# A graph convolution and a top-2 mixture of experts on one core: the first half's rows early with a shorter routing, and fp32 weight products

## The chip, the cores and the metric

One core of a Trainium2 chip runs the whole program. The metric is device time in microseconds (us), the median of repeated executions. The engines are named as in the profile: PE is TensorE's matmul side, PEld its weight loads, DVE is VectorE, ACT is ScalarE, POOL is GpSimd, SP is SyncE, which only issues DMAs here.

## What is computed

The input x has 8 x 1024 rows of 128 values. Two residual blocks follow each other. `_layernorm` is without learned scale.

```python
# block 1: graph convolution, x = x + gnn(layernorm(x))
A_norm = A + eye;  deg = A_norm.sum(0) + A_norm.sum(1) - diag(A_norm);  dinv = rsqrt(deg)
agg = einsum('nm,bmd->bnd', A_norm * dinv[:, None] * dinv[None, :], features)
h = relu(batchnorm(agg @ W1.T + b1, g1, be1))          # 128 -> 256
out = batchnorm(h @ W2.T + b2, g2, be2)                # 256 -> 128, over all 8192 rows
# block 2: shared expert plus the two best of 8 private ones, x = x + ffn(layernorm(x))
shared = gelu(x @ W1s + b1s) @ W2s + b2s               # 128 -> 512 -> 128
rw = softmax(x @ Wr);  topw, topi = top_k(rw, 2);  topw = topw / topw.sum()
routed = sum over the two chosen e of topw[e] * (gelu(x @ W1p[e] + b1p[e]) @ W2p[e] + b2p[e])
return x + shared + routed
```

## The kernel before

There are 64 blocks of 128 rows; a tile is 512 rows (NT = 16 tiles), a half is 8 tiles. Every matmul that must be close to fp32 is done as `three_pass`: both operands are cut into a high and a low fp16 part, and three fp16 matmuls (lines 1231 to 1233) add up in PSUM. The order of the work on each engine is written out by hand; engines meet at semaphores. The stages, in order:

1. **Adjacency** (to about 42 us): eight row chunks are loaded, transposed on PE, and cut into fp16 parts; row and column sums give `dinv`. POOL cuts the expert weights (`cut`) from here until about 120 us.
2. **Aggregation and first product** (to about 172 us). `aggregate` multiplies a tile by the adjacency (24 fp16 matmuls of 512 columns). DVE's `agg_low` scales the result into `aggf` (L840), ACT's `agg_high` makes the high part (L571), DVE makes the low part (L842), and `first_product` does two `three_pass` (6 matmuls) with W1. ACT's `hidden_out` writes the result to `hpre`, and DVE takes its statistics (L847). DVE also normalises the next batch (`normalise`, `normalised_low`) between these steps.
3. **Second product** (to about 222 us). For each tile: ACT `relu` (two instructions, L607), DVE cuts the high part (`c_low`, L896) and half of the low part (L899), POOL the other half of the low part (L501), PE does two `three_pass`, ACT's `second_out` (L612) moves the result out of PSUM, and DVE takes statistics (L903).
4. **Residual x2** (to about 249 us). For each tile: ACT applies the batch norm (L628), PE transposes back (L1318), DVE adds x (`add_x`, L924) and takes statistics (`x2_stats`, L929). `variance` runs once for each half, and POOL takes the inverse root (`inverse_root`, L449).
5. **Rows and routing of the first half, then of the second** (to about 338 us). For a tile: DVE `rows_out` (L965), ACT `pay_high`, DVE `pay_low` (L972), PE `rows_t` (L1331), ACT `turned`, PE `logits`, DVE `logits_out` (L976). After 8 tiles DVE chooses two experts for each row (`choose`, `weigh`, `take_ranks`, `bases`, `place`: L1010 to L1069), with a prefix count by PE's `ranks` between. Beside it the shared expert runs on the first WHOLE = 8 tiles as `shared_up` (12 fp16 matmuls), `gelus_whole` and `whole_down` (16 fp32 matmuls and 4 for the bias, L1368), with DVE's `shared_out` (L1117) at the end of a tile.
6. **Shared expert, the other 8 tiles** (to about 392 us), with both parts in fp16: ACT computes gelu twice (`gelus_parted`, L660), DVE takes the difference (`shared_low`, L1112), PE does `parted_down`. In its midst DVE runs `make_tables` and `cut_bias` (L1075 to L942).
7. **Dispatch**: when a half is routed, POOL writes its rows, block by block, to the lists of the experts (`dispatch`, L511, an indirect DMA for each of 64 blocks); blocks of a tile wait for that tile's `shared_out`.
8. **Routed experts**: two phases of 39 tiles of 256 rows. SP issues for each tile a transposing load (L384, L395) and a plain load (L389, L400); phase 1 begins when all 64 blocks are dispatched.

Of the kernel before, what the change touches and what calls it, by code (L numbers as in the profile page):

```python
# [18 lines left out]
P = 128  # L19
D = 128  # L20
NODES = 1024
BATCH = 8
# [3 lines left out]
H = 256  # L26
# [18 lines left out]
WHOLE = 8  # L45
# [17 lines left out]
def build(nc, x, adj, W1, b1, g1, be1, W2, b2, g2, be2, Wr, W1s, b1s, W2s, b2s, W1p, b1p, W2p, b2p, out):  # L63
# [38 lines left out]
    with ctx:  # L102
# [3 lines left out]
        def sem(name):  # L106
# [37 lines left out]
        scratch = [region2[:, 6144 + 512 * u:6656 + 512 * u] for u in range(2)]  # L144
# [4 lines left out]
        mh = misc[:, 2048:3072].bitcast(f16)  # L149
        agg_hi = [mh[:, 1024 * u:1024 * u + 512] for u in range(2)]  # L150
        agg_lo = [mh[:, 1024 * u + 512:1024 * u + 1024] for u in range(2)]
# [5 lines left out]
        mc = misc[:, 2048:4096].bitcast(f16)  # L157
        hr_hi = [mc[:, 2048 * u:2048 * u + 1024] for u in range(2)]
        hr_lo = [mc[:, 2048 * u + 1024:2048 * u + 2048] for u in range(2)]
# [7 lines left out]
        rt = [wprep[:, 256 * n:256 * n + 256] for n in range(16)]  # L167

# [6 lines left out]
        w1t_hi, w1t_lo = sb("w1t_hi", H, f16), sb("w1t_lo", H, f16)  # L175
        w2t_hi, w2t_lo = sb("w2t_hi", H, f16), sb("w2t_lo", H, f16)
# [61 lines left out]
        prep_ready = sem("prep_ready")  # L238
# [7 lines left out]
        agg_done, agg_f, agg_h, agg_l = sem("agg_done"), sem("agg_f"), sem("agg_h"), sem("agg_l")  # L246
        up1_done, up1_out = sem("up1_done"), sem("up1_out")
        bn_ready, scale_in, wr_cut = sem("bn_ready"), sem("scale_in"), sem("wr_cut")
        c_relu, c_hi, c_lo, c_lo2, c_mm, c_out = (sem(n) for n in ("c_relu", "c_hi", "c_lo", "c_lo2", "c_mm", "c_out"))
        y_done, y_t, x2_done = sem("y_done"), sem("y_t"), sem("x2_done")  # L250
        row_done, row_t, xt_out, lg_done, lg_out = (
            sem(n) for n in ("row_done", "row_t", "xt_out", "lg_done", "lg_out"))
# [38 lines left out]


        @block.sync
        def _(sp):
# [85 lines left out]
            def load_first(i):  # L380
# [3 lines left out]
                sp.dma_start_transpose(xt_ring[u].rearrange("p (s n) -> p s n", s=2),  # L384
                                       rows_of(xs, i, slice(0, D)).bitcast(f16)).then_inc(xt_loaded[u], 16)
                r, turn = i % RING8, i // RING8
# [5 lines left out]
            def load_second(i):  # L392
# [3 lines left out]
                                       rows_of(xs2, g, slice(0, D)).bitcast(f16)).then_inc(xt_loaded[u], 16)  # L396
                r, turn = i % RING8, i // RING8
# [19 lines left out]
            for i in range(TILES):  # L417
                load_second(i)
# [5 lines left out]
        def _(pool):  # L424
            pool.sem_inc(c_lo2, RING)
# [78 lines left out]
            for s in range(HALVES):  # L504
                inverse_root(rstd[:, s * HB:(s + 1) * HB], sm2[:, s * HB:(s + 1) * HB], HB, 8 + s)
# [37 lines left out]
        def _(act):  # L543
            act.sem_inc(c_out, RING)
# [4 lines left out]
            nc.scalar.activation(w1t_hi[:, :], bank[6][:, 0:H], ACT.Copy, scale=WSCALE).then_inc(prep_hi, 1)  # L549
            nc.scalar.activation(w2t_hi[:, :], bank[6][:, H:2 * H], ACT.Copy, scale=WSCALE).then_inc(prep_hi, 1)  # L550
# [17 lines left out]
            def agg_high(u, t):  # L568
                act.wait_ge(agg_f, t + 1)

                nc.scalar.activation(agg_hi[u], aggf[u], ACT.Copy).then_inc(agg_h, 1)  # L571
# [93 lines left out]
            for t in range(HT):  # L665
                pay_high(t)
                if t >= 1:
                    turned(t - 1)
# [844 lines left out]
```

## Time and profile before

| | us |
|---|---|
| median of 3 runs | 673.61 (670.73 to 674.39) |
| the profiled execution, its own time | 671.53 |
| its span, first to last instruction | 669.8 |
| mean granted TensorE clock | 0.909 |
| busy: PE, DVE, ACT, POOL | 529.7, 466.5, 356.8, 341.7 |

The span is shorter than the time by 1.7 us of start and end. The shares are means over stages that are bound by different engines. A number such as 0.50 for the granted clock is a share of 2.4 GHz.

### The profile page before, as it was taken

To read this page: it belongs to the slowest core of one execution; us is meant where nothing else is said; L and a number is where in the kernel's file an instruction comes from. 1 tells how busy PE (TensorE), PEld (TensorE's weight loads), DVE (VectorE), ACT (ScalarE), POOL (GpSimd) and SP (SyncE) were. 2 spreads that over 40 slices of the span, in tenths; PEclk is the share of its full clock that TensorE was granted. 3 is DMA by queue.
4 is the path that set the end of the run, shared out by engine and by line. 5 is a ranking of instruction groups with operands and counts; after the bars stand their busy time and mean duration, and the time that the engine had idled before them with its cause. 6 is when DMAs were issued, how large, how long until landed. Compare 5 with 4: busy or idle time off the path is not lost.

```text
span 669.8 us, 17163 instructions
## 1 busy us (share of the span) xinstructions
PE 529.7 (79%) x4929; PEld 382.8 (57%) x4929; DVE 466.5 (70%) x1101; ACT 356.8 (53%) x684; POOL 341.7 (51%) x298
## 2 busy tenths in 40 slices
PE   5939759999366448689896937999999399999991
PEld 3514324444122326577664725998888279898990
DVE  2977888764599897776858624777777257777781
ACT  3712122332497528538474815776766167677770
POOL 4425599100266041047444761676667517667774
PEclk9959888999799756979998978999999889999996
DMA  7930134700700000012116526999999157667740
GB/s 264 311 133 31 35 124 157 238 16 0 297 0 0 0 1 2 1 47 103 60 57 223 184 95 138 230 214 211 216 194 216 43 112 133 140 135 127 133 102 1
DMA packets 100341, 79.12 MB, mean 118 GB/s; under 512 B 49258, under 2 KB 90659, under 8 KB 100275
## 3 DMA queue, kind: packets, MB, share of 16 engines
q1 hardware_dynamic: 90962, 56.99, 34.5%
q0 software_dynamic: 9312, 21.26, 11.9%
q8 instruction: 40, 0.66, 0.4%
q14 instruction: 27, 0.21, 0.1%
HBM read 34.04 MB, written 36.72 MB: 106 GB/s over the span
## 4 chain that ended last, share of the span: by engine, by line
PE 32%; issue 20%; POOL 10%; DVE 9%; ACT 6%; DMA 2%; SPq 2%; ACTq 1%; POOLq 0%; DVEq 0%
PE bank L1232 9%; PE bank L1231 8%; PE bank L1233 8%; PE bank L1368 4%; POOL first_rows L511 4%; POOL result L528 2%; POOL store L501 2%; DVE st L929 2%; ACT region L702 2%; ACT region L650 2%; PE bank L1331 1%; DVE store L924 1%; PE bank L1454 1%; ACT region L660 1%; DVE region L965 1%
## 5 line engine op out<-in xcount | busy, mean ns | idle before, releaser
L1231 PE MATMUL bank<-region 128*128 (+3 forms) x1256 | 299.2, 262 | 44.2 <-DMA region<-first_rows 14.2
L1232 PE MATMUL bank<-region 128*128 (+3 forms) x1256 | 302.8, 262 | 0.2
L1233 PE MATMUL bank<-region 128*128 (+3 forms) x1256 | 301.6, 261 | 0.0
L702 ACT ACTIVATE region<-bank,vec 128x256 f32<-128x256 f32 x312 | 130.3, 470 | 100.7 <-PE bank L1233 75.7
L1231 PEld LDWEIGHTS bank<-region 128*128 128x128 f16 (+1 forms) x1256 | 124.2, 99 | 78.0 <-issue 51.8
L1177 DVE TENSOR_TENSOR region<-region 128x512 f16<-128x512 f32 x156 | 108.2, 693 | 83.7 <-ACT region L711 75.6
L1233 PEld LDWEIGHTS bank<-region 128*128 128x128 f16 (+1 forms) x1256 | 124.7, 99 | 28.9 <-issue 3.5
L1232 PEld LDWEIGHTS bank<-region 128*128 128x128 f16 (+1 forms) x1256 | 124.3, 99 | 28.3 <-issue 3.9
L519 POOL DMA_INDIRECT second_rows<-store x78 | 80.9, 1037 | 51.4 <-DVE store L1199 32.5
L528 POOL DMA_INDIRECT result<-store x78 | 81.6, 1046 | 48.6 <-DVE store L1199 27.2
L511 POOL DMA_INDIRECT first_rows<-store,idx x48 | 50.3, 1047 | 35.7 <-DVE store L1117 22.9
L449 POOL TENSOR_TENSOR rstd<-sm,mhalf 128x8 f32<-128x8 f32 (+1 forms) x10 | 24.0, 2411 | 56.1 <-DVE sm L780 56.1
L1199 DVE SCALAR_TENSOR_TENSOR store<-bank,store 128x128 f32<-128x128 f32 x156 | 46.9, 344 | 3.5 <-PE bank L1233 3.5
L711 ACT ACTIVATE region<-region 128x512 f16<-128x512 f32 x78 | 49.3, 632 | 0.1
L660 ACT ACTIVATE region<-bank,vec 128x512 f32<-128x512 f32 x64 | 37.7, 711 | 16.4 <-DVE region L1112 9.1
L571 ACT ACTIVATE store<-store 128x512 f16<-128x512 f32 x16 | 10.1, 629 | 56.5 <-DVE store L840 56.5
L511 POOL DMA_INDIRECT first_rows<-region,idx x16 | 16.4, 1022 | 42.7 <-DVE store L1069 38.1
L1368 PE MATMUL bank<-region 128*128 128x128 f32 x256 | 36.1, 296 | 0.0
L1454 PE MATMUL bank<-region,ones 128*128 x156 | 34.3, 220 | 1.7 <-DVE store L1199 1.2
L1188 DVE CAST region<-region 128x512 f16<-128x512 f32 x78 | 34.7, 445 | 0.0
L1368 PEld LDWEIGHTS bank<-region 128*128 128x128 f32 x256 | 33.7, 205 | 0.6
L501 POOL TENSOR_TENSOR store<-store 128x512 f16<-128x512 f32 x16 | 26.6, 1662 | 13.8 <-DVE store L896 13.8
(205 smaller groups left out, 786.3 us busy)
## 6 DMA issues: line engine op xcount, KB each, us to landing
store<-first_rows SPq DMA_DIRECT2D x39, 260.0 KB, 4.2
store<-second_rows SPq DMA_DIRECT2D x39, 132.0 KB, 2.2
weights_cut<-wprep SPq DMA_DIRECT2D x9, 512.0 KB, 3.0
region<-weights_cut SPq DMA_DIRECT2D x1, 4608.0 KB, 14.5
region<-in_adj SPq DMA_DIRECT2D x8, 512.0 KB, 7.5
store<-in_x SPq DMA_DIRECT2D x8, 512.0 KB, 8.1
first_rows<-trash SPq DMA_DIRECT2D x15, 260.0 KB
second_rows<-trash SPq DMA_DIRECT2D x15, 260.0 KB
```

Source lines behind the costliest of these rows:

```text
L511: pool.indirect_dma_start(xs, bass.IndirectOffsetOnAxis(idx[:, blk:blk + 1], 0), pay[blk // PB][:, blk % PB * RW:(blk % PB + 1) * RW], Non ...
L519: pool.indirect_dma_start(xs2, bass.IndirectOffsetOnAxis(row[:, AT:AT + 1].bitcast(i32), 0), row, None, bounds_check=E * RCAP - 1, oob_is_ ...
L528: pool.indirect_dma_start(out, bass.IndirectOffsetOnAxis(row[:, WHO - D:WHO - D + 1].bitcast(i32), 0), row[:, 0:D], None, bounds_check=TOK ...
L660: ins = nc.scalar.activation(o[:, c * T:(c + 1) * T], bank[c][:, :], ACT.Gelu, bias=vec[:, VEC["b1s"][0] + c:VEC["b1s"][0] + c + 1], scale ...
L702: nc.scalar.activation(h32[:, 2 * T * u + c * TR:2 * T * u + (c + 1) * TR], bank[2 * u + c // 2][:, c % 2 * TR:(c % 2 + 1) * TR], ACT.Gelu ...
L711: nc.scalar.activation(hb_hi[r % RING4][:, 0:2 * TR], h32[:, 2 * T * u:2 * T * u + 2 * TR], ACT.Copy).then_inc(hi_a, 1)
L1177: tt(hb_lo[r % RING4][:, w], h32[:, 2 * T * (r % 2) + w.start:2 * T * (r % 2) + w.stop], hb_hi[r % RING4][:, w], ALU.subtract).then_inc(lo ...
L1199: ins = stt(y, bank[4 + r % RING4][:, j * D:(j + 1) * D], row[:, j, weight:weight + 1], y, ALU.mult, ALU.add)
L1231: mm(o, lh, rh, start=start, stop=False)
L1232: mm(o, lh, rl, start=False, stop=False)
L1233: return mm(o, ll, rh, start=False, stop=stop)
L1368: ins = mm(o, h_all[t % 2][:, c * T + j * P:c * T + (j + 1) * P], w2s[:, c * D:(c + 1) * D], start=False, stop=c == FC - 1)
```

## The change

- `first_product` and the second product use one fp32 matmul instead of `three_pass`, on `aggf` and `hr` themselves and on transposed fp32 weights `w1t` and `w2t`. `agg_high`, the second half of `agg_low`, `c_low` and POOL's loop of L501 are gone. `second_out` goes from ACT to DVE.
- `x2_steps` does the residual for tiles 0 to 7 before the rows of the first half, for tiles 8 and 9 before `choose(0)`, and for 10 to 15 after `place(0)`; ACT's `affine` and PE's `turn_back` are ordered to fit. `variance` and POOL's roots come in four groups of 16 columns; two of the roots stand between dispatches.
- The logits of a half stay in PSUM (`logits_out` is gone). The routing works on them there, uses one exponential of the difference between the two best, and lets PE add the counts of earlier blocks (`incl16`).
- WHOLE goes from 8 to 6, so that two more tiles of the shared expert are done in parts; up-products of tiles 0 to 3 share banks 2 and 3, since `turn_back` still uses banks 0 and 1.
- SP issues the first four transposing loads of a phase ahead of the first four plain ones.

```diff
-WHOLE = 8
+WHOLE = 6
+EARLY = 4
+AHEAD = 10
...
+        def shared_bank(t, c):
+            return 2 + c % 2 if t < EARLY else c
...
             for i in range(RING4):
+                turn_first(i)
+            for i in range(RING4):
                 load_first(i)
             for i in range(RING4, TILES):
+                turn_first(i)
                 load_first(i)
...
-            with pool.Fori(0, NT // 2) as i:
-                for u in range(2):
-
-                    pool.wait_ge(c_hi, 2 * i + u + 1)
-                    pool.tensor_tensor(hr_lo[u][:, T:], hr[u][:, T:], hr_hi[u][:, T:], ALU.subtract).then_inc(c_lo2, 1)
...
                 for n in range(HB):
                     dispatch(s, n)
+                    if s == 0 and n in (BT - 1, 3 * BT - 1):
+                        row_roots(2 + n // (2 * BT))
...
             def relu(u, t):
-                wait_alone(act, c_lo, t + 1, act_tick)
-                wait_alone(act, c_lo2, t + 1, act_tick)
+                wait_alone(act, c_mm, t + 1, act_tick)
...
-            def agg_low(u, t, wait_free):
+            def agg_out(u, t, wait_free):
                 v.wait_ge(agg_done, t + 1)
                 if wait_free:
                     v.wait_ge(up1_done, 2 * t - 2)
                 tt(aggf[u], bank[u][:, :], dinvrow[:, u * T:(u + 1) * T], ALU.mult).then_inc(agg_f, 1)
-                v.wait_ge(agg_h, t + 1)
-                tt(agg_lo[u], aggf[u], agg_hi[u], ALU.subtract).then_inc(agg_l, 1)
...
+            def second_out(u, t):
+                v.wait_ge(c_mm, t + 1 + RING)
+                ts(out2[:, ds(t * T, T)], bank[u][:, :], vec[:, 6:7], None, ALU.add).then_inc(c_out, 1)
...
+            def x2_steps(first, end):
+                add_x(first % 2, first)
+                for t in range(first, end):
+                    if t + 1 < end:
+                        add_x((t + 1) % 2, t + 1)
+                    x2_stats(t)
+                    if t % BT == BT - 1:
+                        v.wait_ge(stats_done, t + 1)
+                        variance((t - BT + 1) * BT, PB)
...
             def choose(s):
...
+                v.wait_ge(lg_done, (s + 1) * HT)
+                raw = three(bank[7][:, 0:HB * E])
...
+                link(reduce(m1, raw, AX.X, ALU.max))
+                link(tt(three(X), raw, eb(m1), ALU.subtract))
+                link(stt(three(Z), three(X), 0.0, be(desc8[:, :]), ALU.is_equal, ALU.mult))
                 link(reduce(f1, three(Z), AX.X, ALU.max))
...
+                    ins = nc.vector.tensor_tensor_scan(incl16[:, w], segment[:, :], oh16[:, w], 0.0, ALU.mult, ALU.add)
+                ins.then_inc(oh_ready, 1)
...
+                link(tt(d3, bank[6][:, :].rearrange("p (q b) -> p q b", b=HB),
+                        run_at[:, :].rearrange("p (q o) -> p q o", o=1).broadcast_to((P, 2 * E, HB)), ALU.add))
+                link(tt(prod, diff, oh16, ALU.mult))
...
-            logits_out(HT - 1)
+            x2_steps(HT, AHEAD)
+            shared_out(4, 0)
             choose(0)
+            shared_out(4, 1)
+            weigh(0)
+            place(0)
+            x2_steps(AHEAD, NT)
+            shared_out(4, 2)
+            v.wait_ge(pool_pow, BATCH + 6)
             rows_out(HT)
             rows_out(HT + 1)
...
-                pe.wait_ge(agg_l, t + 1)
+                pe.wait_ge(agg_f, t + 1)
...
+                    mm(bank[2 + 2 * u + g][:, :], w1t[:, w], aggf[u], start=True, stop=True).then_inc(up1_done, 1)
...
+                        ins = mm(bank[u][:, :], w2t[:, w], hr[u][:, g * T:(g + 1) * T], start=g == 0, stop=g == HG - 1)
...
+            def turn_back(t):
+                pe.wait_ge(y_done, t + 1)
+                pe.wait_ge(x2_done, t + 1)
...
             logits(HT - 1)
+            turn_back(AHEAD)
+            turn_back(AHEAD + 1)
             whole_down(1)
...
             ranks(0)
+            shared_up(2)
+            turn_back(AHEAD + 2)
             whole_down(2)
+            turn_back(AHEAD + 3)
+            shared_up(3, (0, 1))
+            turn_back(AHEAD + 4)
+            shared_up(3, (2, 3))
+            turn_back(AHEAD + 5)
+            whole_down(3)
...
+                if n in (0, 1, 4, 5):
+                    if n == 0:
+                        pe.wait_ge(x2_done, NT + RING)
+                    shared_up(4 + n // 4, both)
+                if n in (3, 4):
+                    whole_down(4, (2 * n - 6, 2 * n - 5))
+                if n == 7:
+                    whole_down(5, (0, 1))
             logits(NT - 1)
+            whole_down(5, (2, 3))
+            shared_up(WHOLE)
             ranks(1)
```

## Rows read from the trace of the kernel before

**Rows 1.** Windows: length, busy us (instructions) of PE, PEld, DVE, ACT, POOL, clock, DMA share, GB/s.

```profile
191.00:218.00 27.00, 17.45 (x72) 6.06 (x72) 25.35 (x34) 22.21 (x32) 18.52 (x12) 1.00 0.00 0
286.40:292.10 5.70, 5.70 (x28) 5.51 (x29) 5.49 (x12) 0.00 (x0) 0.00 (x0) 0.50 0.00 0
292.10:316.90 24.80, 23.58 (x278) 18.34 (x276) 15.13 (x46) 18.58 (x27) 18.91 (x19) 1.00 0.27 96
```

**Rows 2.** The chain that ended last, where dispatch hands over: start, us, what.

```profile
398.44 2.53 DMA first_rows<-store,idx
401.48 1.32 SPq L384
```

**Rows 3.** Timeline of DVE, aggregation: start, us, instruction, idle before and its releaser.

```profile
126.93 0.69 DVE L842 TENSOR_TENSOR store<-store 128x512 f16<-128x512 f32 x1 [0.70 <-ACT store L571]
```

**Rows 4.** Timeline of PE, aggregation and first product.

```profile
116.03 0.39 PE L1231 MATMUL bank<-store,w1t_hi 128*128 128x512 f16 x1 [0.55 <-DVE store L842]
...
135.46 0.38 PE L1231 MATMUL bank<-store,w1t_hi 128*128 128x512 f16 x1
...
136.75 0.38 PE L1231 MATMUL bank<-region 128*128 128x512 f16 x1
...
170.17 0.39 PE L1231 MATMUL bank<-store,w1t_hi 128*128 128x512 f16 x1 [0.88 <-DVE store L842]
```

**Rows 5.** Timeline of PE: two fp32 products (four records) and what follows them.

```profile
52.22 1.88 PE L1283 MATMUL bank<-store,onesf 128*128 128x512 f32 x4
...
53.93 0.38 PE L1231 MATMUL bank<-region 128*128 128x512 f16 x1
```

**Rows 6.** Timeline of the second product, all engines.

```profile
176.83 2.93 ACT L607 ACTIVATE store<-region,bnc,bna 128x512 f32<-128x512 f32 x4 [4.38 <-DVE bnc L891]
...
196.45 1.66 POOL L501 TENSOR_TENSOR store<-store 128x512 f16<-128x512 f32 x1 [0.63 <-DVE store L896]
...
198.74 1.66 POOL L501 TENSOR_TENSOR store<-store 128x512 f16<-128x512 f32 x1 [0.63 <-DVE store L896]
...
218.99 0.69 DVE L903 BATCH_NORM_STATS2 st_bn<-region 128x6 f32<-128x512 f32 x1 [1.59 <-ACT region L612]
```

**Rows 7.** Timeline of DVE: residual of tiles 7 to 9, first rows.

```profile
235.11 0.87 DVE L929 BATCH_NORM_STATS2 st<-store 128x6 f32<-128x128 f32 x4
...
237.15 0.68 DVE L924 TENSOR_TENSOR store<-store,bank 128x512 f32<-128x512 f32 x1
...
248.86 2.21 DVE L965 TENSOR_SCALAR region<-region,mean,rstd 128x128 f32<-128x128 f32 x8
```

**Rows 8.** Timeline of DVE: steps of both routings.

```profile
273.91 0.42 DVE L1010 TENSOR_REDUCE wprep<-wprep 128x32 f32<-128x256 f32 x1
274.37 0.42 DVE L1012 TENSOR_TENSOR wprep<-wprep 128x256 f32<-128x256 f32 x1
...
287.92 1.27 DVE L1057 TENSOR_TENSOR_SCAN wprep<-gw,wprep 128x256 f32<-128x256 f32 x2
...
316.87 0.42 DVE L1010 TENSOR_REDUCE wprep<-wprep 128x32 f32<-128x256 f32 x1
...
334.86 0.39 DVE L1069 CAST store<-wprep 128x16 int32<-128x16 f32 x2
```

**Rows 9.** Timeline of DVE: tables, then ends of shared tiles 13 to 15.

```profile
348.90 0.17 DVE L1075 CAST vrows<-vrows 128x16 int32<-128x16 f32 x1
...
358.54 2.48 DVE L1112 TENSOR_TENSOR region<-region 128x512 f16<-128x512 f32 x4
...
382.55 0.69 DVE L1117 SCALAR_TENSOR_TENSOR store<-bank,store 128x512 f32<-128x512 f32 x1
...
388.05 0.68 DVE L1117 SCALAR_TENSOR_TENSOR store<-bank,store 128x512 f32<-128x512 f32 x1
...
391.30 0.69 DVE L1117 SCALAR_TENSOR_TENSOR store<-bank,store 128x512 f32<-128x512 f32 x1 [2.57 <-PE bank L1233]
```

**Rows 10.** Timeline of PE at the start of the routed experts.

```profile
410.02 0.28 PE L1231 MATMUL bank<-region 128*128 128x256 f16 x1 [0.80 <-DMA region<-first_rows]
```

More of the change, by code:

```diff
@@ L167, in build @@
         rt = [wprep[:, 256 * n:256 * n + 256] for n in range(16)]
+        scratch = [wprep[:, 9 * 256 + T * u:9 * 256 + T * (u + 1)] for u in range(2)]
         ident = sb("ident_sb", P)
@@ L416, in _ @@
                 sp.wait_ge(passed_on[u], 16 * RB * len(range(u, TILES, RING8)))
-            for i in range(TILES):
+            for i in range(RING4):
+                turn_second(i)
+            for i in range(RING4):
+                load_second(i)
+            for i in range(RING4, TILES):
+                turn_second(i)
                 load_second(i)
@@ L608, in relu, with affine @@
                                          bias=bnc[:, g:g + 1], scale=bna[:, g:g + 1]).then_inc(c_relu, 1)
[L610 to L616 removed]
+            with act.Fori(0, NT // 2) as i:
                 for u in range(2):
[L618 to L621 removed]
+                    relu(u, 2 * i + u)
             act.wait_ge(bn_ready, 2)
[L625 to L629 removed]
+            def affine(t):
+                wait_alone(act, y_t, t + 1, act_tick)
+                nc.scalar.activation(ybuf[t % 2], out2[:, t * T:(t + 1) * T], ACT.Identity,
+                                     bias=bnc[:, HG:HG + 1], scale=bna[:, HG:HG + 1]).then_inc(y_done, 1)
+            for t in range(AHEAD):
+                affine(t)
             def pay_high(t):
@@ L642, in exponentials @@
                 act.wait_ge(exp_in, s + 1)
-                nc.scalar.activation(rt[3], rt[2], ACT.Exp).then_inc(exp_done, 1)
+                nc.scalar.activation(second_exp, apart, ACT.Exp, scale=1.0 / WSCALE).then_inc(exp_done, 1)
             def gelus_whole(t, chunks=range(FC)):
@@ L947, in _ @@
             cut_bias(b2s_raw[:, :], b2s_hi, b2s_cut, b2s_full).then_inc(wr_cut, 1)
-            add_x(0, 0)
-            for t in range(NT):
-                if t + 1 < NT:
-                    add_x((t + 1) % 2, t + 1)
-                x2_stats(t)
-                if t % HT == HT - 1:
-                    v.wait_ge(stats_done, t + 1)
-                    variance((t - HT + 1) * BT, HB)
+            def x2_steps(first, end):
[7 more added lines that the diff above has]
+                        variance((t - BT + 1) * BT, PB)
+            x2_steps(0, HT)
             def rows_out(t):
@@ L989, in _ @@
             reduce = nc.vector.tensor_reduce
-            L, Z, X, EX = rt[0], rt[1], rt[2], rt[3]
-            oh1, oh2 = rt[4], rt[5]
-            m1, f1, m2, f2, S, t1, t2, t3 = [rt[15][:, 32 * n:32 * n + HB] for n in range(8)]
-            L3 = three(L)
-            def two(n):
-                return wprep[:, 256 * n:256 * n + 2 * HB * E]
-            both_oh, diff, incl, sums, prod = two(4), two(7), two(9), two(11), two(13)
-            t12 = rt[15][:, 32 * 5:32 * 5 + 2 * HB]
-            def kbe(ap):
-                return ap.rearrange("p (k b e) -> p k b e", k=2, e=E)
@@ L1035, in weigh @@
-                link(tt(t3, t1, t2, ALU.add))
-                link(nc.vector.reciprocal(t3, t3))
+                first, second = small[4], second_exp
+                link(ts(first, second, 1.0, None, ALU.add))
+                link(nc.vector.reciprocal(first, first))
                 for k in range(2):
```

271 lines of the change are left out of this document (91 added, 180 removed).

## Prediction

> **What bounds the kernel now.** I read the windows by stage first, then the chain, then the timelines of the engines that the chain names. The kernel is a line of stages with a different bound in each, so each stage is costed by itself.
>
> Between 191 and 218 us (second product) DVE is busy 25.35 of 27.00 us and PE only 17.45 [rows 1]. The chain goes through POOL here: its instruction takes 1.66 us and starts again after 2.29 us, which is the pace of a tile [rows 6]. In the aggregation, DVE is the late one until about 116 us: PE stands before the first product until L842 is done. After that PE runs on, and what DVE does no longer counts [rows 4]. From 222 to 249 us DVE adds and takes statistics for all 16 tiles before the first row is normalised [rows 7]. At the other end the routed experts begin when the last dispatch has landed, and SP's first transposing load starts at 401.48 [rows 2]. The dispatches go out tile by tile behind `shared_out`, whose last tiles come 5.50 us apart [rows 9]. So time is won only by what brings the last shared tile forward.
>
> **Aggregation: 2 us won.** The low part (0.69) and the wait for ACT's high part (0.70) go from DVE's line [rows 3]: 1.4 us a tile. Four tiles stand in line before the product at 116.03, so I let it start 5.3 us earlier (bounds 2.8 and 8.4: two tiles, or all six before it). From there PE is the bound, and the product got dearer: six fp16 matmuls took 136.75 - 135.46 = 1.29 us [rows 4], two fp32 ones 53.93 - 52.22 = 1.71 [rows 5]. Ten products with 0.42 more each cost 4.2, and the wait of 0.88 at the last one goes [rows 4]: 3.3 back. Net -2.0, with bounds -5.1 and +6.9 (16 times 0.42 to pay, and no relief).
>
> **Second product: 6 us won.** Before: 176.83 to the end of the last statistics, 218.99 + 0.69 = 219.68, is 42.9 us [rows 6]. After, a tile needs ACT's relu (2.93 for two tiles, 1.5 each [rows 6]), PE's 1.71, and DVE's move and statistics (two instructions of 0.69). There are two buffers, so two tiles cost 1.71 + 1.5 and two hand-overs between engines. I take 0.6 for both, an estimate between 0 and 1.2; half of the sum is 1.92 a tile (bounds 1.71, which is PE alone, and 2.2). Sixteen tiles are 30.7. PE stands before it while the batch norm's scale is made, and after a pause in the routing it ran at a granted clock of 0.50, 1.2 GHz, for 5.7 us [rows 1], so the first tiles cost 2.5 more. With the first relu (1.6) and the tail of move and two statistics (2.3) it is 37.1: -5.8 (bounds -9 and -1.3). POOL's subtraction and `c_low` are off the line; `second_out` fits under PE's 1.71 with 1.4.
>
> **Residual halved: 11 us won before the first rows.** Before, DVE finishes tile 7 at 235.98, one `variance` fills the time to 237.15, and the first rows start at 248.86 [rows 7]. After, they start behind tile 7 and two small variances, one more than before (1.2), and tile 8's `add_x` (0.6) is no longer ahead: 237.7, so -11.1. The root on POOL is done by then for the first group. The rows of the first half keep their 25 us (273.91 - 248.86 [rows 7, 8]), since ACT and PE do the same as before; ACT's two extra `affine` and DVE's `x2_steps(8, 10)` in front of `choose` add 1.0. `choose(0)` starts at 273.9 - 2.0 - 5.8 - 11.1 + 1.0 = 256.0.
>
> **Routing: 18 becomes 11.3 us.** The second half's routing took 334.86 + 0.39 - 316.87 = 18.4 [rows 8]. Eleven steps of 0.46 (start to start [rows 8]), a small one, and the two scans of 1.27 make `choose` 6.4; `shared_out` 0.6; `weigh`, two short steps and six tiny ones, 1.4; `place` 2.9 from two steps of 0.7, two of 0.45 and small ones. Steps that read PSUM or write every 32nd element have no row of their own; I give them the price of L1010 and L1012 (bounds: nothing, and twice that for four of them, +1.8). `place(0)` ends at 267.3, 25 us earlier.
>
> **What is late next.** The early dispatch is worth little, since POOL waits for `shared_out` of later tiles. The two roots that now stand between dispatches hold only dispatches behind them, and these have that slack. DVE next does tiles 10 to 15 (1.4 each, as tiles 9 to 15 took in [rows 7]), two variances, and waits for `turn_back` between whole products, about 3: 13.5 us, to 280.8. Only then comes `shared_out(2)`, and PE's `whole_down(3)` waits for it with all `rows_t` of the second half queued behind. That wait is new: PE stands some 4 us, and the down-product then runs at half clock as it did after a pause before, 1.9 us a block for three blocks [rows 1] and about 1 for the last, 6.7. Rows start at 288.1. In the window from 292.10, 23.58 us of PE work [rows 1] held 16.6 of whole products (2.6 for an up, 3.9 for a down), so a tile's rows and logits cost about 0.85. The new loop has 5.2 of ups, 5.9 of downs and 6.8: 17.9, and gelus stand before both downs; I take 21.7 (bounds 17.9 and 24.8, the old window). `choose(1)` starts at 309.8, 7.1 early; `route_ready` comes at 321.1, 14.1 early.
>
> **The shared tail.** Tile 6 is now done in parts and its gelus are ready when routing ends; four subtractions (2.5), four more paced by ACT, and `shared_out` take it to 327.6. Tables and bias keep 358.54 - 348.90 = 9.6 [rows 9]: subtractions restart at 337.2 instead of 358.54, 21.3 early. But two more tiles follow at 5.5 each: -10.3 for the last `shared_out` (391.30 [rows 9] becomes 381.0). POOL, which had a backlog at the end, gets another 0.5: dispatch ends 10.8 us earlier.
>
> **Routed experts: 1 us won.** PE waited 0.80 us for the third transposing load in phase 1 [rows 10]. With the four transposes first, that wait goes in both phases; later loads come no sooner, since four plain loads now stand before the fifth transpose. I take 0.5 a phase (bounds 0 and 1.2).
>
> **Sum.** -10.8 - 1.0 = -11.8. The profiled execution has span 669.8 and time 671.53, so 658 and 659.7. The median of the runs is 2.1 above that execution; 673.6 - 11.8 gives **662 us**. A measurement of this kernel can tell about 0.5% (3.4 us) from no change.
>
> **Rivals.**
>
> *More is won, 653 us.* `whole_down(3)` keeps the full clock (-2.7), the loop of the second half runs at PE's work plus 1 (-2.8), the aggregation reaches its lower bound (-3.1). For it: these are bounds from rows. Against: each wait is in the written order.
>
> *The fp32 products give it back, 671 us.* DVE's relief in the aggregation does not reach PE, since POOL's weight cutting beside it holds DVE up all the same, and all 16 products pay 0.42: +6.9 instead of -2.0, so 670.7, no measurable change. For it: no row says how much of DVE's line before 116 us is L842. Against: PE's wait there was for L842 itself [rows 4], and it vanishes.
>
> *PE stays at half clock in the second product, 684 us (slower).* Its place is the loop from 176 to 214: at 1.2 GHz a tile costs 3.42 instead of 1.92, 14 tiles lose 21 and with a longer hand-over 22. It decides against the change when a tile takes 0.84 us more than I say (14 times that is 11.8), a granted clock of about 0.62 there. Against: with 17.45 us busy of 27.00 the clock stayed at 1.00 [rows 1], and the new loop keeps PE busier. The Trainium skill has a rule for it ("TensorE: Matmul & The Clock Gate", "A second HAM failure mode: psum-queue depth-cycling"): short idles between groups of matmuls that cycle through PSUM banks can make the clock swing between its levels. By that rule the time would be this rival's; the trace of before does not bear it out.
>
> **Chances.** My forecast 0.62, with its own range 656 to 668; more won 0.18; given back 0.14; half clock 0.06. Leaving out about 2 in 10, the range is 651 to 671. Faster by over 0.5% (below 670.2): the first two and a little of the third, 0.82; within 0.5%: 0.11; slower: 0.07.
>
> **What would show it.** Right: the gap of POOL's L501 gone and a pace near 1.9 us between fp32 pairs at clock 1.00; fp32 pairs of 1.71 us in the aggregation with PE waiting less before tile 7; first rows about 19 us earlier, the first routing about 11 us long, the first dispatch near 268; PE idle before `whole_down(3)`; the last `shared_out` near 381 and SP's first transpose near 391. Wrong: a granted clock near 0.5 between 180 and 210, second-half rows starting after 295, or more than 5.5 us a tile in the shared tail.

## The result, and the profile after

The changed kernel takes 656.47 us (median of four, 655.98 to 657.69), the one before 672.17 beside it (670.24 to 674.39): a ratio of 0.9768, 95% interval 0.9746 to 0.9790, 15.7 us won. The profiled execution has span 654.7 (before 669.8) and a mean granted clock of 0.920 (0.909). The prediction said 662 within 651 to 671, faster. The time lies inside the range, and at the edge of the forecast's own 656 to 668. Three of its terms do not hold: the aggregation, the shared tail, and the routed phases; their errors go both ways, so that the sum comes so near is partly luck.

**Aggregation and first product.** First the kernel after: TensorE's waits between 58 and 166 us, then its timeline.

```profile
PE bank L1234 <- DVE store L832: 1.0, 1, 1.0
```

```profile
87.48 1.88 PE L1234 MATMUL bank<-store,w1t 128*128 128x512 f32 x4
94.38 1.88 PE L1234 MATMUL bank<-store,w1t 128*128 128x512 f32 x4
...
149.55 1.88 PE L1234 MATMUL bank<-store,w1t 128*128 128x512 f32 x4
151.27 0.38 PE L1190 MATMUL bank<-region 128*128 128x512 f16 x1
```

A tile is 6.90 us (94.38 - 87.48), its fp32 pair 1.72 (151.27 - 149.55), against 1.71 in [rows 5]. From the fourth tile on TensorE waits for nothing.

Two views of the kernel before that the prediction did not rest on: TensorE's waits from 59 to 177 us, and windows (columns as in [rows 1]).

```profile
PE bank L1231 <- DVE store L842: 13.0, 5, 5.4
```

```profile
77.00:82.00 5.00, 5.00 (x17) 1.86 (x15) 4.93 (x17) 0.00 (x0) 4.75 (x3) 0.66 0.01 3
87.00:92.00 5.00, 5.00 (x17) 1.95 (x16) 4.81 (x8) 0.09 (x1) 4.74 (x3) 0.66 0.01 2
97.00:102.00 5.00, 1.57 (x4) 0.57 (x5) 4.30 (x5) 1.78 (x3) 4.91 (x3) 0.55 0.29 103
102.00:107.00 5.00, 5.00 (x19) 2.05 (x18) 4.12 (x5) 1.89 (x3) 4.74 (x4) 0.76 0.40 118
```

Five waits make 13.0 us, where the prediction's four tiles in line made 5.3. And in these windows, each behind one of the three longest waits (4.2, 2.0 and 5.4 us), TensorE's mean granted clock lies between its two levels, 1.2 and 2.4 GHz: of the 16.57 busy us in the four, an estimated 5.3 are there only because of the lower clock (5.00 x 0.34 twice, 1.57 x 0.45, 5.00 x 0.24). In the kernel after every window from 57 to 122 has a clock of 1.00.

The stage ends when VectorE has the first batch norm's scale. This scale and the second batch norm's, in the kernel before:

```profile
176.45 0.16 DVE L891 TENSOR_TENSOR bnc<-vec,bnc 128x2 f32<-128x2 f32 x1
...
221.55 0.16 DVE L917 TENSOR_TENSOR bnc<-vec,bnc 128x1 f32<-128x1 f32 x1
```

The first of them in the kernel after, 11.6 us earlier:

```profile
164.85 0.16 DVE L881 TENSOR_TENSOR bnc<-vec,bnc 128x2 f32<-128x2 f32 x1
```

**Second product.** Timeline of ACT and DVE, and one window, of the kernel after.

```profile
165.36 2.93 ACT L608 ACTIVATE store<-region,bnc,bna 128x512 f32 x4 [4.51 <-DVE bnc L881]
...
186.35 0.75 DVE L885 TENSOR_SCALAR region<-bank,vec 128x512 f32 x1 [0.38 <-PE bank L1264]
...
188.45 0.75 DVE L885 TENSOR_SCALAR region<-bank,vec 128x512 f32 x1 [0.75 <-PE bank L1264]
...
190.18 0.75 DVE L885 TENSOR_SCALAR region<-bank,vec 128x512 f32 x1 [0.38 <-PE bank L1264]
...
200.47 1.28 DVE L889 BATCH_NORM_STATS2 st_bn<-region 128x6 f32<-128x512 f32 x2
```

```profile
177.00:199.00 22.00, 21.30 (x47) 7.84 (x46) 16.00 (x24) 16.69 (x22) 0.00 (x0) 1.00 0.00 0
```

Against [rows 6]: from the first relu to the last statistics 36.4 us (165.36 to 201.75) instead of 42.9. Two tiles take 3.83 (190.18 - 186.35), 1.91 each. TensorE is busy 21.30 of 22.00 us at full clock.

**Residual, rows, routing.** Timeline of DVE, after.

```profile
203.62 0.16 DVE L903 TENSOR_TENSOR bnc<-vec,bnc 128x1 f32<-128x1 f32 x1
...
219.50 2.16 DVE L954 TENSOR_SCALAR wprep<-region,mean,rstd 128x128 f32<-128x128 f32 x8
...
243.62 0.42 DVE L990 TENSOR_REDUCE wprep<-bank 128x32 f32<-128x256 f32 x1
...
245.45 1.28 DVE L994 TENSOR_TENSOR wprep<-wprep 128x256 f16<-128x256 f32 x1
...
256.22 0.17 DVE L1035 CAST store<-wprep 128x16 int32<-128x16 f32 x1
...
269.01 0.68 DVE L1083 SCALAR_TENSOR_TENSOR region<-bank,region 128x512 f32<-128x512 f32 x1
...
298.53 0.42 DVE L990 TENSOR_REDUCE wprep<-bank 128x32 f32<-128x256 f32 x1 [5.53 <-PE bank L1192]
...
311.03 0.25 DVE L1035 CAST store<-wprep 128x16 int32<-128x16 f32 x2
```

The second scale (203.62) is 17.9 us earlier, the first rows 29.4 us earlier than in [rows 7], `choose(0)` 30.3 earlier than in [rows 8], but `choose(1)` only 18.3. A routing takes 12.8 instead of 18.4.

**Shared tail and dispatch.** Timeline of DVE, then the chain.

```profile
328.95 2.48 DVE L1078 TENSOR_TENSOR region<-region 128x512 f16<-128x512 f32 x4
...
373.72 0.69 DVE L1083 SCALAR_TENSOR_TENSOR store<-bank,store 128x512 f32<-128x512 f32 x1 [2.57 <-PE bank L1192]
```

```profile
380.92 2.56 DMA first_rows<-store,idx
383.99 1.32 SPq L384
```

Against [rows 9] and [rows 2]: subtractions restart 29.6 us earlier, but the last `shared_out` comes 17.6 earlier and SP starts 17.5 earlier. The end of the span is only 15.1 earlier: in this trace the routed phases are 2.4 us longer, where the prediction had them 1.0 shorter.

Set beside the stages, a pattern is plain: the two products had won 17.9 us when the first product and the second were done (11.6 and 6.3 from scale to scale), and the last `shared_out` is 17.6 earlier. All that rows, routing and shared tiles did between came to nothing at the dispatch in this trace. The experiments test that.

### The profile page after: what moved, and what is told of

It reads as the page before. It is cut to its first block, busy times and chain, and to the rows that moved or that the text cites. A ratio compares the mean times of both kernels' runs of the same rounds, so it can differ in the third digit from the quotient of the medians.

```text
span 654.7 us, 16865 instructions
## 1 busy us (share of the span) xinstructions
PE 536.6 (82%) x4899; PEld 388.4 (59%) x4899; DVE 434.9 (66%) x1057; ACT 348.5 (53%) x664; POOL 313.9 (48%) x284
## 3 DMA queue, kind: packets, MB, share of 16 engines
q0 software_dynamic: 9312, 21.26, 11.4%
## 4 chain that ended last, share of the span: by engine, by line
PE 52%; DVE 17%; issue 9%; DMA 6%; POOL 5%; ACT 5%; SPq 2%; ACTq 1%; POOLq 0%; DVEq 0%
PE bank L1191 13%; PE bank L1190 13%; PE bank L1192 12%; PE bank L1264 4%; PE bank L1234 3%; PE bank L1326 3%; DMA region<-first_rows 2%; POOL result L538 2%; POOL first_rows L521 2%; DVE st L777 1%; DVE region L758 1%; DMA second_rows<-store 1%; DVE st L915 1%; ACT region L698 1%; DVE store L820 1%
## 5 line engine op out<-in xcount | busy, mean ns | idle before, releaser
L1190 PE MATMUL bank<-region 128*128 (+3 forms) x1288 | 306.5, 261 | 45.7 <-DMA region<-first_rows 15.6
L1191 PE MATMUL bank<-region 128*128 (+3 forms) x1288 | 310.3, 262 | 0.1
L1192 PE MATMUL bank<-region 128*128 (+3 forms) x1288 | 309.4, 261 | 0.0
L1190 PEld LDWEIGHTS bank<-region 128*128 128x128 f16 (+1 forms) x1288 | 127.9, 99 | 80.8 <-issue 53.3
L1136 DVE TENSOR_TENSOR region<-region 128x512 f16<-128x512 f32 x156 | 108.1, 693 | 86.4 <-ACT region L707 74.4
L1191 PEld LDWEIGHTS bank<-region 128*128 128x128 f16 (+1 forms) x1288 | 127.9, 99 | 29.8 <-issue 7.0
L1192 PEld LDWEIGHTS bank<-region 128*128 128x128 f16 (+1 forms) x1288 | 128.3, 100 | 28.7 <-issue 2.4
L521 POOL DMA_INDIRECT first_rows<-store,idx x48 | 48.3, 1007 | 50.1 <-DVE store L1083 37.6
L582 ACT ACTIVATE region<-bank,vec 128x512 f32 (+1 forms) x32 | 21.9, 686 | 56.5 <-PE bank L1234 56.5
L653 ACT ACTIVATE region<-bank,vec 128x512 f32<-128x512 f32 x80 | 47.0, 721 | 7.1 <-DVE region L1078 7.0
L1264 PE MATMUL bank<-store,w2t 128*128 128x512 f32 x64 | 31.9, 645 | 7.8 <-ACT store L608 7.0
L1078 DVE TENSOR_TENSOR region<-region 128x512 f16<-128x512 f32 x40 | 26.9, 688 | 15.5 <-ACT region L653 15.4
L521 POOL DMA_INDIRECT first_rows<-region,idx x16 | 16.3, 1022 | 38.6 <-DVE store L1035 34.2
```

The costliest lines, as they stand in the source:

```text
L521: pool.indirect_dma_start(xs, bass.IndirectOffsetOnAxis(idx[:, blk:blk + 1], 0), pay[blk // PB][:, blk % PB * RW:(blk % PB + 1) * RW], Non ...
L653: ins = nc.scalar.activation(o[:, c * T:(c + 1) * T], bank[c][:, :], ACT.Gelu, bias=vec[:, VEC["b1s"][0] + c:VEC["b1s"][0] + c + 1], scale ...
L1136: tt(hb_lo[r % RING4][:, w], h32[:, 2 * T * (r % 2) + w.start:2 * T * (r % 2) + w.stop], hb_hi[r % RING4][:, w], ALU.subtract).then_inc(lo ...
L1190: mm(o, lh, rh, start=start, stop=False)
L1191: mm(o, lh, rl, start=False, stop=False)
L1192: return mm(o, ll, rh, start=False, stop=stop)
```

## Experiments

Runs of one group shared a chip and its runs of the kernel before.

### Group 1: the change in parts (before 672.76 us)

**Only the first product in fp32**, on the kernel before:

```diff
                 tt(aggf[u], bank[u][:, :], dinvrow[:, u * T:(u + 1) * T], ALU.mult).then_inc(agg_f, 1)
-                v.wait_ge(agg_h, t + 1)
-                tt(agg_lo[u], aggf[u], agg_hi[u], ALU.subtract).then_inc(agg_l, 1)
...
-                    three_pass(bank[2 + 2 * u + g][:, :], (w1t_hi[:, w], w1t_lo[:, w]), (agg_hi[u], agg_lo[u]),
-                               True, True).then_inc(up1_done, 1)
+                    mm(bank[2 + 2 * u + g][:, :], w1t[:, w], aggf[u], start=True, stop=True).then_inc(up1_done, 1)
```

> The kernel before with only the fp32 first product (the low and high parts of the aggregated tile and the cut of the first weight go). Theory A (TensorE's waits for VectorE in the aggregation sum to 13.0 us over five tiles, not to the 5.3 us that I let it gain, and they also hold its clock at half for some 5 us; all of that goes, against 16 times 0.43 of dearer product): the batch norm's scale is ready near 165.5 instead of 176.45 and the time falls by about 11 us, to 661. Rival B (the prediction's term: -2.0, the rest of the gain seen there came from elsewhere in the change): 670. Rival C (the prediction's own rival, VectorE is held up by GpSimd's weight cutting all the same): no gain or up to 7 us slower, 672 to 679.

Measured: 659.79 us, ratio 0.9804 (0.978 to 0.9829), 13.0 won. The scale of the batch norm is ready at 164.59, 11.9 us earlier. TensorE's waits for VectorE there:

```profile
PE bank L1260 <- DVE store L827: 1.1, 1, 1.1
```

Theory A holds; the prediction's -2.0 and its rival of no gain do not.

**Only the second product in fp32**, on the kernel before:

```diff
-                        ins = three_pass(bank[u][:, :], (w2t_hi[:, w], w2t_lo[:, w]), r, g == 0, g == HG - 1)
+                        ins = mm(bank[u][:, :], w2t[:, w], hr[u][:, g * T:(g + 1) * T], start=g == 0, stop=g == HG - 1)
```

with `c_low` and POOL's subtraction gone and `second_out` on VectorE, as in the change.

> The kernel before with only the fp32 second product. Theory: the stage takes about 36.4 us instead of 42.9 and everything behind it moves by that, 666. Rival: the cold start of TensorE or a half clock in this stage comes from its new surroundings and the stage keeps 40 us or more, 669 to 672; with the half clock throughout, 684.

Measured: 666.62, ratio 0.9902 (0.9877 to 0.9927), 6.1 won; between the two batch norms' scales 38.6 us (176.03 to 214.62) instead of 45.1. As expected; neither the rival's 669 to 672 nor its 684 is met.

**Both products and nothing else of the change:**

> The kernel before with both fp32 products; rows, routing, the eight whole shared tiles and the order of loads as before. Theory A (the two products alone carry the gain: -11.6 and -6.5 by the traces; rows early and the shorter routing give nothing at the last dispatch): 18 us won, 654, so as fast as the whole change (656.5) or 2 faster, with the last dispatch near 380. Rival B (the prediction's sum: early rows and routing bring 3 us at the last dispatch): 3 us slower than the whole change, 659 to 660. Rival C (rows early is worth its 11 us): 667.

Measured: 652.52 (652.15 to 654.64), ratio 0.9707 (0.9678 to 0.9736), 20.2 won. That is all of the change's gain and some more: the interval lies just below the whole change's (0.9746 to 0.9790), so the rest of the change cost some us in these runs. Timeline of DVE and the chain of this run:

```profile
373.22 0.69 DVE L1075 SCALAR_TENSOR_TENSOR store<-bank,store 128x512 f32<-128x512 f32 x1 [2.57 <-PE bank L1191]
```

```profile
379.77 2.49 DMA first_rows<-store,idx
```

Its last `shared_out` is 0.5 us before that of the whole change, though its first rows start at 229.84, 10.3 us later. Theory A holds.

**The whole change without early rows**: all 16 tiles' residual first, WHOLE = 8, the old order of rows and whole products; the shorter routing stays.

```diff
-WHOLE = 6
-EARLY = 4
-AHEAD = 10
+WHOLE = 8
+EARLY = 0
+AHEAD = NT
```

> The whole change without its early rows: all 16 tiles get their residual before the first row, and eight shared tiles are whole again; products, the shorter routing and the order of loads as in the change. Theory A (early rows only moves DVE's residual work behind the first routing, and pays two parted shared tiles of 5.5 us for it; the shorter routing is worth 5 us each time): faster than the change, 646, between 643 and 653. Rival B (the early rows win their 11 us and the shorter routing is the part that gives nothing): 663 or more. Rival C (both give nothing): 656.

Measured: 654.50 (652.58 to 657.21), ratio 0.9716 (0.9687 to 0.9746). Rival C (656) is nearest: beside the run above, the shorter routing (with the new order of loads) gives nothing, and beside the whole change, whose interval this one only touches, the early rows give nothing. Early rows with the old routing have no run. Timeline of DVE from `choose(1)` on:

```profile
298.84 0.42 DVE L985 TENSOR_REDUCE wprep<-bank 128x32 f32<-128x256 f32 x1 [3.08 <-PE bank L1186]
312.24 0.69 DVE L1078 SCALAR_TENSOR_TENSOR store<-bank,store 128x512 f32<-128x512 f32 x1 [3.29 <-PE bank L1320]
319.80 0.69 DVE L1078 SCALAR_TENSOR_TENSOR store<-bank,store 128x512 f32<-128x512 f32 x1 [4.04 <-PE bank L1320]
```

The steps that the shorter routing saves become VectorE's waits for whole products (3.29 and 4.04): from `choose(1)` to the tables 32.3 us (to 331.14), with the old routing in the run above 32.0 (297.40 to 329.43). My expectation of 5 us a routing was wrong: in the first half too the next thing on VectorE waits for a whole product, `shared_out(2)` for 3.79 us where the run above has 0.63.

### Group 2: the reasons (before 671.35 us)

In these and the runs of group 3 the routed experts' transposing loads are plain ones of the same bytes; everything up to the last dispatch is as named. The base:

```diff
-                sp.dma_start_transpose(xt_ring[u].rearrange("p (s n) -> p s n", s=2),
-                                       rows_of(xs, i, slice(0, D)).bitcast(f16)).then_inc(xt_loaded[u], 16)
+                sp.dma_start(xt_ring[u].rearrange("p (s n) -> p s n", s=2),
+                             rows_of(xs, i, slice(0, D)).bitcast(f16).rearrange("(s p) n -> p s n", p=P)).then_inc(xt_loaded[u], 16)
```

> The change with plain loads of the same bytes where the routed experts had transposing ones, so the routed products multiply operands that are not transposed; everything up to the last dispatch is the change's own. It is the base of the runs beside it. All theories: the last dispatch starts near 381 as in the change; behind it the start of each phase gets shorter by what the transposing loads cost more than plain ones, which no row shows, 645 to 657.

Measured: 650.61, inside the 645 to 657; scale 164.82, last dispatch 380.64, SP's first load 383.65, span 647.8.

**VectorE's line refilled:**

```diff
-                tt(aggf[u], bank[u][:, :], dinvrow[:, u * T:(u + 1) * T], ALU.mult).then_inc(agg_f, 1)
+                tt(aggf[u], bank[u][:, :], dinvrow[:, u * T:(u + 1) * T], ALU.mult)
+                v.wait_ge(agg_f, t)
+                tt(pad[:, 0:T], dinvrow[:, 0:T], dinvrow[:, T:2 * T], ALU.subtract)
+                tt(pad[:, T:2 * T], dinvrow[:, 0:T], dinvrow[:, T:2 * T], ALU.subtract).then_inc(agg_f, 1)
```

> The base with plain loads, and two idle instructions of 0.69 us on VectorE behind each aggregated tile, before TensorE may have it: they subtract two constant rows into a buffer that nobody reads, so VectorE's line is as long as before while both products stay fp32. Theory A (what the aggregation won is VectorE's 1.4 us a tile: with it go TensorE's waits of 12 us and the half clock that they bring, some 5 us): 17 us above the base, the batch norm's scale near 182, with granted clocks near 0.66 between 77 and 107 us. Rival B (the waits alone, no clock): 12 above. Rival C (the prediction's term: four tiles stand in line): 5.6 above. Rival D (the wait for ScalarE's part was the hindrance, not VectorE's time): under 2 above.

Measured: 661.13, 10.5 above the base; scale at 176.00, 11.2 later. The scale, TensorE's waits, and the two windows in which its clock fell most:

```profile
176.00 0.16 DVE L885 TENSOR_TENSOR bnc<-vec,bnc 128x2 f32<-128x2 f32 x1
```

```profile
PE bank L1238 <- DVE store L836: 9.3, 5, 3.0
```

```profile
72.00:77.00 5.00, 2.99 (x4) 1.31 (x5) 4.97 (x20) 0.69 (x1) 5.00 (x3) 0.70 0.01 3
...
122.00:132.00 10.00, 8.11 (x26) 3.28 (x27) 9.38 (x20) 2.43 (x3) 0.00 (x0) 0.83 0.88 298
```

The five waits are back, 8.3 us more than in the change, with an estimated 2.3 of lower clock (2.99 x 0.30 and 8.11 x 0.17); together they make 10.6 of the 11.2 by which the scale is late. So VectorE's time is the cause, and rival D falls. But my 17 us was wrong, and rival B's 12 is the nearest number, though the clock did fall: the scale comes at 176.00, where the kernel before had it at 176.45, though each tile of TensorE is 0.43 dearer. While VectorE is the late engine, a dearer product only shortens TensorE's waits. I had added the two prices; the stage takes the longer of the two lines.

**One-hots in the order of their writes:**

```diff
-                link(tt(oh[0], three(Z), eb(f1), ALU.is_equal))
+                link(tt(flat(0), by_expert(Z), every(f1), ALU.is_equal))
```

(and the second likewise; the views run over experts first, then blocks).

> The base with plain loads, and the two one-hot writes of each routing walked in the order of what they write: the two-byte results go out one behind the other, and the four-byte operand is read every 8th element. Theory A (each of them takes 1.28 instead of 0.42 because its two-byte results are written 64 bytes apart, so four of them lose 3.4 us on the path): they take 0.42 to 0.6, and the time is 1.7 to 3.4 under the base. Rival B (the half-precision result itself costs it, in any order): 1.28 as before, the base's time. Rival C (shorter, but hidden behind TensorE's shared work): 0.42 to 0.6 each, the last dispatch where it was, the base's time.

Measured: 648.38, 2.2 under the base. Timeline of DVE:

```profile
244.65 0.62 DVE L1003 TENSOR_TENSOR wprep<-wprep 128x256 f16<-128x256 f32 x1
```

0.62 instead of 1.28, and the first routing 1.3 us shorter. But this trace was 1.1 us ahead already at the second batch norm's scale (202.81 against 203.87), where nothing differs, and its last `shared_out` is 1.2 ahead (372.27 against 373.46). So in these two traces the saving does not reach the dispatch: rival C. The medians alone would fit theory A (2.2 lies in its 1.7 to 3.4, and the intervals of the ratios, 0.9640 to 0.9672 here and 0.9674 to 0.9722 for the base, do not overlap); where their difference beyond the 1.2 comes from is open. The run in group 3 with a shorter routing and these one-hots shows none at the dispatch either.

**Pauses filled**, on the kernel before with both products:

```diff
+            keep_busy(28)
             with pe.Fori(0, NT // 2) as i:
...
+            keep_busy(24)
             pe.wait_ge(x2_done, NT + RING)
```

`keep_busy(n)` issues n matmuls of 512 columns; the first line stands ahead of the second product, the second ahead of the first rows.

> The kernel before with both fp32 products, plain loads in the routed experts as in the base, and idle products on TensorE in two pauses: 28 of 512 columns while the first batch norm's scale is made, 24 between the last residual tile and the first row; they multiply a constant mask into a bank that nobody reads. Theory A (TensorE's clock falls in its own pauses, and the first tiles after each pay for it): the first fp32 pairs of the second product run at their full pace and the stage is 2.5 us shorter than the 36.4 without them, the rows behind the second pause run at a granted clock of 1.00, and the last dispatch starts 2.5 to 5 us before 379.8. Rival B (clock restored, but VectorE and ScalarE set the pace of both stages): clock 1.00 and the same times. Rival C (idle products do not keep the clock): the clock falls as before.

Measured: 646.94, ratio 0.9639 (0.9617 to 0.966). Its partner without fillers, in group 3, has 650.11 and 0.9664 (0.9626 to 0.9702): the times alone differ by 3.2 us, the ratios by 1.7, and the intervals overlap. The traces decide: windows of this run, and below them of the first run with both products, which has the same program there without fillers.

```profile
167.00:172.00 5.00, 4.49 (x10) 1.92 (x11) 1.51 (x3) 3.90 (x7) 0.00 (x0) 1.00 0.86 324
...
233.00:243.00 10.00, 8.21 (x96) 5.29 (x97) 7.43 (x24) 9.18 (x13) 1.55 (x1) 0.83 0.01 2
```

```profile
167.00:172.00 5.00, 4.87 (x8) 1.76 (x8) 0.75 (x1) 2.48 (x4) 0.00 (x0) 0.73 0.75 278
...
233.00:243.00 10.00, 8.47 (x80) 5.54 (x78) 7.01 (x23) 7.70 (x10) 2.36 (x1) 0.58 0.01 2
```

The two batch norms' scales in this run:

```profile
165.22 0.16 DVE L853 TENSOR_TENSOR bnc<-vec,bnc 128x2 f32<-128x2 f32 x1
...
201.73 0.16 DVE L875 TENSOR_TENSOR bnc<-vec,bnc 128x1 f32<-128x1 f32 x1
```

From scale to scale it takes 36.5 us with fillers (36.5 in the second run with them too) and 38.0 to 39.1 in the nine runs of an fp32 second product without; from the first rows to `choose(0)` 24.1 instead of 25.1. The rows behind the second pause reach a clock of 0.83, not theory A's 1.00. The last dispatch starts at 378.19, against 379.77 in the first run with both products and 381.00 in the partner: 1.6 to 2.8 us are won there, theory A at its lower end or just under it.

### Group 3: what was left (before 672.29 us)

> The kernel before with both fp32 products, and plain loads of the same bytes for the transposing ones of the routed experts (their products multiply operands that are not transposed): the run with the filled pauses, without the fillers. Theory A (the fillers won 2.5 us by the trace): 649.3. Rival B (what the trace shows is drift from run to run): 647. By the earlier pair, with transposing loads, it should lie 4 us under the change with plain loads, 646.6, so above that if early rows and routing are worth something.

Measured: 650.11. SP's first load comes at 384.01, with fillers at 381.27. Theory A's 649.3 is nearer than rival B's 647. Beside the change with plain loads (650.61, ratio 0.9698) it gains 0.5 us by the times and 2.3 by the ratios, not the 4 of the pair with transposing loads; so the early rows and the routing cost less here, and still win nothing.

**Late rows, shorter routing with ordered one-hots, pauses filled**, on plain loads:

> Plain loads in the routed experts, both fp32 products, filled pauses, rows after the whole residual and eight whole shared tiles, and the shorter routing with one-hots in order of their writes: the run with the filled pauses, with the routing of 11 us in place of the old one of 18. Theory A (the routing is hidden behind the whole shared products, in which TensorE, ScalarE and VectorE wait for each other in turn): the same 647 within 1 us, choose(1) to the tables still 32 us. Rival B (it paid nothing in the late-rows run only because TensorE's clock fell beside it): 3 us or more under it, 644 or less.

Measured: 646.48, ratio 0.9605 (0.9567 to 0.9644), against 646.94 and 0.9639 with the old routing: 0.5 us by the times, 2.3 by the ratios, whose intervals overlap. The traces decide for theory A: from `choose(1)` to the tables 32.3 us again (294.92 to 327.22), and the last dispatch starts at 377.77 against 378.19. Rival B falls.

**One idle instruction a tile** instead of two:

> The base with plain loads and one idle instruction of 0.69 us on VectorE behind each aggregated tile, where the earlier run had two (11.2 us later at the batch norm's scale). Theory A (VectorE is the late engine in the first seven tiles and each 0.69 is paid there; TensorE's longer tile hides a little of it): 4 to 6 later, scale near 169.5, time 5 above the base, 655.5. Rival B (in the change VectorE and TensorE do not hold each other; the first 0.69 is slack): under 1.5 later, 651 to 652.

Measured: 653.73, 3.1 above the base; scale at 167.35, 2.5 later, with 2.4 us of TensorE's waits. Neither number is met: the first 0.69 us a tile costs 2.5, the second 8.7 more. So the change leaves VectorE a slack of some 0.5 us a tile, an estimate from these two (0.69 x (1 - 2.5 / 8.7)).

## Why the prediction was right, and where it was not

**Aggregation, -2.0: the mis-sized term; it measured -11.6** (-11.9 alone), outside its own bounds of -5.1 and +6.9. The mechanism was right: VectorE is late until about 120 us, then TensorE. Three errors of size lay in it (and four times 1.4 is 5.6, not the 5.3 that it took). "Four tiles stand in line" counted tiles between two rows of [rows 4] instead of asking for the sum of TensorE's waits for L842, 13.0 us. The 1.4 a tile came from a row at 126.93 [rows 3], after GpSimd's weight cutting: up to 120 us the same line takes half as long again. Groups of DVE in the kernel before, from 59 to 120 us and from 124 to 177 us:

```profile
L842 DVE TENSOR_TENSOR store<-store 128x512 f16<-128x512 f32 x7 | 7.2, 1035 | 4.9 <-ACT store L571 4.9
L840 DVE TENSOR_TENSOR store<-bank,store 128x512 f32<-128x512 f32 x7 | 4.7, 677 | 2.0 <-PE bank L1233 2.0
```

```profile
L842 DVE TENSOR_TENSOR store<-store 128x512 f16<-128x512 f32 x8 | 5.5, 693 | 5.6 <-ACT store L571 5.6
L840 DVE TENSOR_TENSOR store<-bank,store 128x512 f32<-128x512 f32 x8 | 5.5, 687 | 8.9 <-PE bank L1233 8.9
```

L842, with both operands in SBUF, falls from 1.04 to 0.69 us when POOL is done; L840, with one operand in PSUM, stays. The Trainium skill has this in "SBUF — State Buffer", section "Who interferes with whom": a VectorE instruction with two SBUF inputs contends with GpSimd's reads, one with at most one does not. The trace agrees (1.04 against 0.69, and 0.68 against 0.69). So the change took away 1.7 us a tile there, not 1.4. The third error: the lower clock behind those waits, some 5 us, was in no term. On TensorE's own line the sum comes out near the measured one: 12.0 of waits (13.0 before, 1.0 after) and 5.3 of lower clock go, 16 times 0.43 of dearer product come, 10.4 of the 11.6. How much the clock would have cost without the waits no run shows: while VectorE is late, what TensorE loses comes off its next wait. The charge of 0.42 a tile for the dearer product was right (pairs of 1.72 against 1.29 in [rows 4]) and is paid only where TensorE bounds. Rival "given back" asked whether relief would reach TensorE at all; it did.

**Second product, -5.8: measured -6.5** (-6.3 from scale to scale). 36.4 against 37.1, 1.91 a tile against 1.92. The cold start was priced at 2.5; filling the pause took 1.5 to 2.6 off. The rival with the half clock falls: a pair of products of 1.72 us came every 1.91, TensorE was busy 21.30 of 22.00 us, and the clock stayed 1.00. By the Trainium skill's rule on short idles between groups of matmuls, drawn there from a kernel with bf16 matmuls of 512 columns ("TensorE: Matmul & The Clock Gate", "A second HAM failure mode: psum-queue depth-cycling"), it would have swung; this trace does not show it.

**Residual halved, -11.1 to the first rows: measured -11.4** (15.9 us from the scale, before 27.3). The rows then took 24.1 us, where I had 25 and 1.0 more.

**Routing, 11.3: measured 12.8.** The two one-hots took 1.28 instead of the 0.42 given them; the bound of +1.8 for steps that "write every 32nd element" held just that.

**What is late next: right.** TensorE's wait before `whole_down(3)`, "some 4 us", in the timeline of PE:

```profile
269.84 0.22 PE L1324 MATMUL bank<-gw,ones 128*128 128x128 f16 x1 [4.13 <-DVE region L1083]
```

Behind it the down-product ran at a clock of 0.58 (270 to 274 us) and took 5.6 us (269.84 to 275.48), where I had 6.7. From `shared_out(2)` to `choose(1)` 29.5 us against 29.0. In these steps the early rows are handed back as the prediction had it: 11.4 won at the first rows, 0.4 of it and of the routing left at `choose(1)` (18.3 against 17.9 from the products).

**The shared tail: 3 us too good.** From the routing's end to the restart of the subtractions 17.7 us (311.28 to 328.95) against 16.1, from there to the last `shared_out` 44.8 against 43.8. Over all behind the products the prediction had -2.5 left (-10.3 against -2.0 - 5.8); measured +0.3 (-17.6 against -17.9). The runs agree: with the products alone the last dispatch starts at 379.77, with everything at 380.92. So early rows and shorter routing give nothing at the dispatch: the next thing is a whole product for which TensorE, ScalarE and VectorE wait in turn, and the two more parted tiles cost 12.0 (44.8 us from the restart to the last `shared_out` instead of 32.8), where I had 11.

**Routed phases, -1.0: wrong in this trace, the cause open.** The wait of the third tile's load is gone, as forecast, but the fifth tile's load, behind the four plain ones, now lets TensorE wait longer (timeline of PE, after; [rows 10] had 0.80):

```profile
398.91 0.28 PE L1190 MATMUL bank<-region 128*128 128x256 f16 x1 [1.06 <-DMA region<-first_rows]
```

TensorE's waits for the loads of the first phase, before and after:

```profile
PE bank L1231 <- DMA region<-first_rows: 14.2, 3, 13.2
```

```profile
PE bank L1190 <- DMA region<-first_rows: 15.6, 4, 13.3
```

So the order gained nothing there. From SP's first load to the end the traces have 267.6, 268.3, 268.7 and 270.5 us with the old order, 270.7 and 270.8 with the new one; with plain loads 264.0 to 264.3 in either order. That points to 2 us lost with transposing loads, but one run with the old order was as long, the other three executions of the late-rows kernel, with the new order, have spans 2.1 to 4.7 us shorter than its traced one, and no run has the direct test, the change with the old order. Of the 4.3 us between the spans of the products alone and the whole change, 3.1 lie in these phases, so that part stays open with it.

**The sum** was -11.8; the span's is -15.1: 10.1 more won up to the end of the second product, nearly all of it in the aggregation, against 3.4 less from there to SP's first load and 3.4 less in the routed phases. Errors of both signs cancelled, so it is in part luck that the sum came within 6 us: the aggregation's error alone would have put it at 652, the very end of the range. The rival "more is won" (653) is nearer to 656.5 than my 662, but was right on the aggregation alone: `whole_down(3)` did not keep the full clock, and the loop of the second half took 23.1 us (275.48 to 298.53), not PE's work plus 1. The best version of the whole computation here is the one with the two products alone, 652.52.

## What to carry to other kernels

Where two engines alternate as the late one, sum the waits of the one for the other over the whole stage, and add an estimate of what its clock lost behind them; do not count tiles between two rows, and take durations from the stretch that is slow. A step that is moved ahead wins only what is not handed back at the next wait: find that wait first. And time the parts of a change one by one; here the two fp32 products carried all of it.

## What the runs showed of the hardware

- A VectorE instruction of 128x256 results took 1.28 us when it wrote two-byte results 64 bytes apart, 0.42 when it wrote four-byte ones in order, and 0.62 when the two-byte ones lay one behind the other and the four-byte operand was read every 8th element.
- 28 idle fp16 products of 512 columns in a pause of 7 us kept TensorE at a granted clock of 1.00, where it was 0.71 without (0.73 in the window behind it); 24 in a later pause lifted the rows behind it from 0.58 to 0.83, though TensorE had been at 0.50 before them.
- Plain loads instead of transposing ones shortened the two routed phases by 3 to 7 us in all.
